# Eight dense destination tiles instead of five in a graph layer's aggregation

### Which function is being tuned?

```python
# x (6250, 256); src, dst (200000,) int32, dst ascending, drawn as floor(6250 * u**2): low rows get most edges
xn = layernorm(x)
h_sparse = maxk(xn @ W_neigh, 32)                       # 32 largest of each row
summed = segment_sum(h_sparse[src], dst, 6250)          # the aggregation
deg = segment_sum(ones, dst, 6250)
x = x + xn @ W_self + summed / max(deg, 1) + mix(xn)    # linear attention, gate of GELU and sigmoid
x = x + ffn(layernorm(x))                               # top half minus one of the rows, 256 -> 1024 -> 256
```

### What was edited?

There are eight dense tiles. The first three turns hold two each: their ten positions are two halves of five, in which 4, 4 and 5 windows are counted in the first three positions, six pieces are summed in the fourth, and two in the fifth, which is the dense tile's. The last two turns are as before, with one dense tile each. The loop over turns becomes two loops, and the places of tiles, tables and windows are worked out per loop. Where a position has more parts than the gathered groups are cut into, a segment of visits is followed by several parts. One buffer (hg_pre) moves into another region.

```diff
...
-    ND = 5
+    TURNS_OF = (3, 2)
+    HALVES = (2, 1)
     PER = 10
+    SUB = tuple(PER // h for h in HALVES)
+    FIRST_N = (0, TURNS_OF[0] * PER)
+    FIRST_DENSE = (0, TURNS_OF[0] * HALVES[0])
+    FIRST_SPARSE = (0, TURNS_OF[0] * HALVES[0] * (SUB[0] - 1))
+    ND = FIRST_DENSE[1] + TURNS_OF[1] * HALVES[1]
...
-    SHARE = [2, 2, 2, 2, 2, 2, 1, 0, 0, 0]
+    SHARE = ((4, 4, 5, 0, 0), (2, 2, 2, 2, 2, 2, 1, 0, 0, 0))
     PIECES = ((0, 7), (7, 14), (14, 20), (20, 26), (26, 32), (32, 38), (38, 44), (44, 50))
-    SUMMED = {7: (0, 1, 2), 8: (3, 4, 5), 9: (6, 7)}
+    SUMMED = ({3: (0, 1, 2, 3, 4, 5), 4: (6, 7)}, {7: (0, 1, 2), 8: (3, 4, 5), 9: (6, 7)})
...
-        def tile_at(i, s):
-
-            return i if s == PER - 1 else i * (PER - 1) + s + ND
-
-        def tile_after(i, s, ahead):
-            return tile_at(i, s + ahead) if s + ahead < PER else tile_at(i + 1, s + ahead - PER)
+        class Place:
+
+
+            def __init__(self, loop, i, s):
+                self.loop, self.i, self.s, self.sub = loop, i, s, SUB[loop]
+                self.r, part = s % self.sub, s // self.sub
+                self.n = i * PER + (s + FIRST_N[loop])
+                self.half = i * (PER // 2) + (s // 2 + FIRST_N[loop] // 2)
+                self.d = i * HALVES[loop] + (part + FIRST_DENSE[loop])
+                share = SHARE[loop]
+                first = sum(share[:self.r])
+                self.windows = range(first, first + share[self.r])
+                self.summed = SUMMED[loop]
+                self.dense = self.r == self.sub - 1
+                self.last = s == PER - 1
+                sparse = (part * (self.sub - 1) + self.r) + (ND + FIRST_SPARSE[loop])
+                self.tile = self.d if self.dense else i * (HALVES[loop] * (self.sub - 1)) + sparse
+
+            def after(self, ahead):
+                s = self.s + ahead
+                return Place(self.loop, self.i, s) if s < PER else Place(self.loop, self.i + 1, s - PER)
 
         def positions(engine, position):
 
 
-            with engine.Fori(0, ND) as i:
-                k = 0
-                for s in range(PER):
-                    position(i * PER + s, i, s, range(k, k + SHARE[s]))
-                    k += SHARE[s]
+            for loop in range(len(TURNS_OF)):
+                with engine.Fori(0, TURNS_OF[loop]) as i:
+                    for s in range(PER):
+                        position(Place(loop, i, s))
...
+                if not at.last:
+                    self.ahead = load(self.engine, n + (1 + T_G1))
+                    if at.dense:
+                        self.end, self.visits = load(self.engine, n + 1), load(self.engine, n + (1 + T_VIS))
...
         def cut(engine, g0, g1, parts):
 
             if parts < 2:
                 return [g0, g1]
             middle = engine.snap((g0 + g1) // 2)
+            first = [engine.snap((g0 + middle) // 2)] if parts > 3 else []
             last = [engine.snap((middle + g1) // 2)] if parts > 2 else []
-            return [g0, middle] + last + [g1]
+            return [g0] + first + [middle] + last + [g1]
+
+        def shared(parts, segments):
+
+            return [parts[len(parts) * m // segments:len(parts) * (m + 1) // segments] for m in range(segments)]
...
-                if s + 1 == min(SUMMED):
+                if at.r + 1 == min(at.summed):
                     with act.If(dense > 0):
                         load_h(0)
                         load_h(1)
-                if s in SUMMED and s < PER - 1:
+                if at.r in at.summed and not at.dense:
                     with act.If(dense > 0):
-                        for q in SUMMED[s]:
-                            act.wait_ge(s_hfree, i * len(PIECES) + (q + 1))
+                        for q in at.summed[at.r]:
+                            act.wait_ge(s_hfree, d * len(PIECES) + (q + 1))
                             load_h(q + 2)
...
                     cuts = cut(pe, g0, g1, len(parts) + len(sums))
-                    for at, (first, end) in enumerate(zip(cuts, cuts[1:])):
+                    segments = len(cuts) - 1
+                    for first, end, counted, rows in zip(cuts, cuts[1:], shared(parts, segments), shared(sums, segments)):
                         with pe.If(end > first):
                             with pe.Fori(first, end) as g:
                                 visit(finals, g, True, total)
-                        if at < len(parts):
-                            count_window(i, *parts[at])
-                        elif at < len(sums):
-                            from_rows(sums[at])
+                        for part_of in counted:
+                            count_window(d, *part_of)
+                        for q in rows:
+                            from_rows(q)
                     visit(finals, g1, False, total)
...
-                if s == min(SUMMED):
-                    pe.wait_ge(s_evac, (i + 1) * NW + 2)
+                if r == min(summed):
+                    pe.wait_ge(s_evac, d * NW + (NW + 2))
                     pe.matmul(dense_sum[:, 0:2], zeros16[:, 0:T], zeros16[:, 0:2], start=True, stop=False, skip_group_check=True)
-                if s in SUMMED:
-                    from_rows(SUMMED[s][0])
+                if r in summed:
+                    from_rows(summed[r][0])
...
                     cuts = cut(dve, g0, g1, len(parts))
-                    for at, (first, end) in enumerate(zip(cuts, cuts[1:])):
+                    for first, end, here in zip(cuts, cuts[1:], shared(parts, len(cuts) - 1)):
                         with dve.If(end > first):
                             with dve.Fori(first, end) as g:
                                 visit(finals, g, at4)
-                        if at < len(parts):
-                            window(i, *parts[at])
+                        for part_of in here:
+                            window(d, *part_of)
                     visit(finals, g1, at4)
...
```

More of the change, by code:

```diff
@@ L102, in build @@
     LW = T + 1
-    SHARE = [2, 2, 2, 2, 2, 2, 1, 0, 0, 0]
+    SHARE = ((4, 4, 5, 0, 0), (2, 2, 2, 2, 2, 2, 1, 0, 0, 0))
     PIECES = ((0, 7), (7, 14), (14, 20), (20, 26), (26, 32), (32, 38), (38, 44), (44, 50))
-    SUMMED = {7: (0, 1, 2), 8: (3, 4, 5), 9: (6, 7)}
+    SUMMED = ({3: (0, 1, 2, 3, 4, 5), 4: (6, 7)}, {7: (0, 1, 2), 8: (3, 4, 5), 9: (6, 7)})
     TURNS = 5
-    assert sum(SHARE) == NW and len(SHARE) == PER and KEYS <= 512 and ND * PER == NT and PER % TURNS == 0 and PER % 2 == 0
+    assert all(sum(share) == NW and len(share) == sub for share, sub in zip(SHARE, SUB))
+    assert KEYS <= 512 and sum(TURNS_OF) * PER == NT and PER % TURNS == 0 and PER % 2 == 0
     assert PIECES[-1][1] == NT and len(PIECES) % 2 == 0
@@ L222, in build @@
         shifted = region_v.take([T, 1])
+        hg_pre = region_v.take([GH, T])
         root, square, halved = region_v.take([T, 1]), region_v.take([T, 1]), region_v.take([T, 1], I32)
@@ L295, in build @@
         hgT = sb("hgT", [GH + 1, T])
-        hg_pre = sb("hg_pre", [GH, T])[:]
         gsT = sb("gsT", [NT + 3, T])
@@ L386, in build @@
         SMALL = 8 * 16
-        SETUP = 24
+        SETUP = 25
         DIGIT = 3
@@ L418, in __init__, with enter @@
                 self.engine, self.end, self.ahead, self.visits = engine, None, None, None
-            def enter(self, n, s):
-                if s == 0:
+            def enter(self, at):
+                n = at.n
+                if at.s == 0:
                     self.end, self.visits = load(self.engine, n), load(self.engine, n + T_VIS)
@@ L425, in enter, with look_ahead @@
                 g0, self.end = self.end, self.ahead
[L426 to L430, removed]
+                return g0, self.end, self.visits + (at.r + 1)
+            def look_ahead(self, at):
+                n = at.n
+                if not at.last:
+                    self.ahead = load(self.engine, n + (1 + T_G1))
+                    if at.dense:
+                        self.end, self.visits = load(self.engine, n + 1), load(self.engine, n + (1 + T_VIS))
         def count_bank(k):
@@ L441, in build, with agg_bank @@
         p_sum, y_sum = bank[5][0:T, 0:C], bank[5][0:T, C:2 * C]
-        def agg_bank(s):
-            return dense_sum if s == PER - 1 else bank[0][0:T, :]
+        def agg_bank(at):
+            return dense_sum if at.dense else bank[0][0:T, :]
         def cut(engine, g0, g1, parts):
@@ L461, in __init__, with look @@
                 self.engine, self.end, self.spans = engine, None, {}
-            def look(self, i, windows):
-                for k in windows:
-                    at = i * NW + (k + T_WIN)
+            def look(self, place):
+                for k in place.windows:
+                    at = place.d * NW + (k + T_WIN)
                     first = load(self.engine, at, 1, NPAIR + NEDGE) if k == 0 else self.end
@@ L486, in load_x, with load_yw @@
             spread(engine, x_all[:, i * XL:(i + 1) * XL, 0:C], x_t[:, i * XL:(i + 1) * XL, :], s_xload[i])
```

(93 more changed lines are left out.)

### Where does the old version spend its time?

How to read it: one execution, slowest core, us unless ns; L and a number is a source line. 1 busy time by engine, 2 the same in 40 slices (tenths; PEclk the granted TensorE clock), 3 DMA queues, 4 the chain that set the end, 5 groups by cost and what they waited for, 6 DMA issues and landing times. The chain is left out here.

```text
span 1857.4 us, 38959 instructions
## 1 busy us (share of the span) xinstructions
PE 1491.7 (80%) x8607; PEld 1104.8 (59%) x8608; DVE 1206.0 (65%) x3828; ACT 433.7 (23%) x970; POOL 1222.9 (66%) x1350
## 2 busy tenths in 40 slices
PE   1698658877777787897878799888899998999971
PEld 0454356454555565675656677666777777778761
DVE  5999985976655333585653368754478744877456
ACT  1354321011111111121211222222223222333210
POOL 2265566777777777677777767777577775777200
PEclk9799868987777788998987899989899999999975
DMA  9122233333333386343438634448444485445764
GB/s 220 46 80 72 64 105 110 98 108 106 109 110 109 111 204 165 100 118 108 118 110 205 168 98 120 117 123 216 129 117 119 119 220 129 120 119 151 178 133 138
DMA packets 150921, 236.26 MB, mean 127 GB/s; under 512 B 26368, under 2 KB 115420, under 8 KB 150780
## 3 DMA queue, kind: packets, MB, share of 16 engines
q0 software_dynamic: 52480, 142.82, 27.3%
q10 hardware_dynamic: 67816, 62.99, 13.1%
q1 hardware_dynamic: 30484, 28.76, 6.4%
HBM read 208.46 MB, written 26.01 MB: 126 GB/s over the span
## 5 line engine op out<-in xcount | busy, mean ns | idle before, releaser
L666 POOL DMA_INDIRECT ring<-rows_d,stage x1088 | 1086.9, 999 | 374.5 <-issue 298.9
L1014 PE MATMUL bank<-ring,region_v 128*125 x1260 | 417.3, 444 | 170.4 <-SPq L565 150.0
L1014 PEld LDWEIGHTS bank<-ring,region_v 128*125 x1260 | 185.2, 147 | 306.5 <-issue 232.3
L1385 DVE SCALAR_TENSOR_TENSOR region_v<-iota,tile_start,dstT 128x500 f16 x315 | 232.0, 739 | 95.4 <-issue 52.5
L1477 DVE TENSOR_SCALAR col_deg<-bank 125x1 f32<-125x1 f32 x50 | 7.9, 158 | 385.8 <-PE bank L1096 365.6
L975 PE MATMUL bank<-region_v 128*125 128x256 f32 x848 | 217.9, 415 | 17.0 <-issue 16.8
L1412 DVE TENSOR_SCALAR region_k<-iota,win_start,region_k 128x500 f16 x622 | 227.6, 407 | 0.6
L1015 PE MATMUL bank<-ones,region_v 128*125 128x2 f16 x1260 | 217.6, 173 | 0.0
L988 PE MATMUL bank<-region_k 128*125 x622 | 194.4, 430 | 17.1 <-DVE region_k L1412 5.6
L968 PEld LDWEIGHTS bank<-region_v 128*128 128x128 f32 x1664 | 196.1, 194 | 2.8
L975 PEld LDWEIGHTS bank<-region_v 128*125 128x125 f32 x848 | 170.7, 207 | 45.2 <-issue 17.5
(11 more groups left out here) (284 smaller groups left out, 1894.3 us busy)
## 6 DMA issues: line engine op xcount, KB each, us to landing
region_k<-rows_d ACTq DMA_DIRECT2D x30, 672.0 KB
ring<-rows_d,stage POOLq DMA_INDIRECT x1088
region_k<-rows_d ACTq DMA_DIRECT2D x10, 784.0 KB
region_v<-xT_d ACTq DMA_DIRECT2D x53, 125.0 KB
xT_d<-region_r ACTq DMA_DIRECT2D x51, 125.0 KB, 2.2
rows_d<-region_r SPq DMA_DIRECT2D x50, 125.0 KB
region_k<-in_x_dram ACTq DMA_DIRECT2D x50, 125.0 KB
yw_d<-region_v ACTq DMA_DIRECT2D x50, 125.0 KB
```

The costliest lines, as they stand in the source:

```text
L666: pool.indirect_dma_start(out=ring[:, c, :], out_offset=None, in_=rows_d, in_offset=bass.IndirectOffsetOnAxis(ap=stage[:, c:c + 1], axis=0 ...
L1014: m = pe.matmul(total, onehot_s, row_s, start=False, stop=False, skip_group_check=True)
L1385: dve.scalar_tensor_tensor(out=part(hot_bytes, HOT, SLOT_HOT, hot, 0, SLOT_HOT).bitcast(F16).rearrange("p (a t) -> p a t", a=GC), in0=iota ...
```

### How long did it take before?

| | |
|---|---|
| median of 3 runs | 1857.58 us (1856.05 to 1859.89) |
| profiled execution, its time and its span | 1859.2 us, 1857.4 us |
| mean granted clock of TensorE | 0.883 |
| TensorE busy | 1491.7 us (80%) |
| VectorE busy | 1206.0 us (65%) |
| GpSimd busy | 1222.9 us (66%) |
| ScalarE busy | 433.7 us (23%) |
| indirect gathers (L666) | 1088, 1086.9 us busy |
| matmuls that count (L988), two per pair of chunks | 622 |
| one-hots for visits (L1385) | 315 |
| matmuls of counts with rows (L1057) | 250 |

### What was expected?

GpSimd's gathers bound the first three turns; afterwards VectorE 790 us, TensorE's extra 150 and loop starts 16 make 956, plus 18, against 1012: -38; last turns -8, some 20 lost in the first turn: 1833 us, range 1800 to 1872.

### What happened to the run time?

New time over old: 1.0117, so slower.

| | us | ratio to before, 95% interval |
|---|---|---|
| before | 1856.81 (1852.79 to 1866.73, 10 runs) | |
| changed | 1880.40 (1871.20 to 1887.64, 10 runs) | 1.0117 (1.0090 to 1.0144) |

The changed kernel is 24 us slower. The prediction was 1833 us, with 1800 to 1872 us as its range.

The account below looks back on a forecast made before the run.

Parts of the forecast that it names:

- the gathers led and would stop leading: First three turns: GpSimd's gathers set the pace, 973 of 1012 us; with eight dense tiles they take 805 us.
- the price of the other positions: First three turns outside six-piece sums: VectorE 10.3 us per position, 0.98 per pair, 0.77 per visit; dense positions 6 us longer.
- the engines' alternation: First three turns: some 18 us more where the engines alternate, on top of 956 us.
- the 20 us: First turn: some 20 us lost, as positions with 38 to 45 pairs tie TensorE to VectorE at a low clock.
- the fourth and fifth turns: Last two turns: they count tiles 6 and 7, not 3 and 4, 14 pairs fewer, -8 us.
- the summing positions: Six positions of the first three turns: TensorE lasts about 19 us longer than VectorE there, some waits for loads included.
- VectorE's part: VectorE's time in a position: 7.9 us blocked plus a 2.4 us tail, 10.3 us, and 0.77 us per visit.
- strongest way to the other side: First three turns: VectorE-led counting and waits for piece loads cost 10 us more per dense tile, about 1880 us; slower 0.26.

### Why was the prediction wrong?

**The main cause.** A dense tile's sum multiplies its counts with all rows, 50 tiles of f16 rows or 6.4 MB, loaded in eight pieces. The change puts this sum into two positions, six pieces in one of them; before, it had three. The DMA queues are then full, at 235 to 239 GB/s with the gathers beside the loads, and TensorE waits for pieces and afterwards works at a lower clock. The six positions with six pieces took 44, 44, 44, 44, 41 and 42 us. With the loads cut to one tile per piece ("small loads" below) they took 167 us in all, not 259, and the kernel 1786.7 us, not 1880.4. The kernel with five dense tiles gains only 17 us by the same cut, to 1840.8. With small loads in both kernels the change is thus a gain of 54 us (2.9%); with the full loads it is a loss of 24 us. With all the work in place, but the same pieces summed in three positions and the counts made in two, the changed kernel took 1838.1 us, 1.1% faster than before.

**Right: the gathers led and would stop leading.** The prediction said that GpSimd's gathers set the pace of the first three turns and that fewer of them would leave room. With 128 fewer, GpSimd's waits for a free slot of the ring rose from 61.8 to 257.4 us, and TensorE's waits for gathered rows fell from 150.0 to 5.2 us.

**Nearly right: the price of the other positions.** For the first three turns the prediction added up 956 us, and allowed 18 us for the engines' alternation and some 20 more for the first turn: 974 to 994 us. In this sum the six positions with six pieces stood at 209 us, so all others at 765 to 785 us. They took 793 us (1052 in all, less 259), and 797 with small loads. That the three turns took 964 us with small loads (377 + 303 + 284) agrees with the sum by luck: there the six positions took 42 us less than priced, and the others 12 to 32 us more. The reason given for the 20 us, a low clock in the first turn, did not come about: the granted clock was 0.96 in that turn, 0.82 before. The prediction put the fourth and fifth turns 8 us down in all; they were 17 us down (219 and 212 us against 228 and 220).

**The step that failed: the summing positions.** The prediction had six of them 19 us longer than VectorE's part, "some waits for their loads" included, and gave no working for the 19. VectorE's part is 10.3 us and 0.77 us per visit, about 5.5 us, so that makes 35 us each, 209 in all. They took 259. The first three turns came out at 1052 us, 58 above the upper 994: 50 of these are the summing positions and 8 the others, and the last two turns gave 9 back. So the 50 us are as large as the whole miss (1880 against 1833). TensorE's work itself was sized high: the positions take 27 to 30 us where the loads are small. What was not worked out is the traffic. The trace before already had it: while it summed, the first of three positions ran with the queues at 0.98 of their time and 241 GB/s,

```profile
1251.00:1281.00 30.00, 26.14 (x162) 20.57 (x161) 13.59 (x42) 7.11 (x15) 22.87 (x25) 0.96 0.98 241
1281.00:1308.00 27.00, 23.40 (x144) 17.82 (x143) 11.16 (x35) 5.77 (x13) 20.81 (x22) 0.94 0.72 191
1308.00:1327.00 19.00, 17.16 (x134) 14.61 (x132) 7.88 (x31) 5.77 (x13) 14.61 (x16) 0.91 0.57 159
```

as these stretches of the kernel before show (columns: TensorE, its weight loads, VectorE, ScalarE and GpSimd busy, granted clock, share of the queues, GB/s). In the changed kernel some 29 gathers of 131 KB and most of the pieces have to pass in one position: 239 GB/s x 41 us is 9.8 MB, 3.8 of gathers and 6.0 of pieces and the position's other transfers. An estimate from 6.4 MB of pieces and 3.8 MB of gathers at 240 GB/s gives 42 us, where 35 were allowed. It is a rough one, since the first pieces start to land just before the position and the last lands after it.

**The waits were mostly bytes, not latency.** With half of each piece loaded, in as many transfers into the same two buffers, the kernel took 1801.7 us: 79 of the 94 us between full and small loads were back. Whether a third buffer, or pieces loaded earlier, would do as well as a third position was not tried; in three of the counting positions the queues stood at 0.30 to 0.42 of their time.

**Named, with its time.** The prediction's strongest way to the other side was that counting led by VectorE and pieces that wait for loads, in two positions and not three, cost 10 us more per dense tile, and the kernel takes about 1880 us. The pieces did cost that: 50 us more than the prediction's sum over six dense tiles, and 92 more than with small loads. The counting did little: the other positions were 8 to 28 us over their price, and a kernel that builds one key one-hot per pair, not two, took 1864.7 us, only 16 us less. In the position looked at TensorE, at 0.61 to 0.74 us a pair, then leads the counting. So the 1880 us came true by one of its two causes; that it hits the measured time to the microsecond is luck.

**Where the gain of the gathers is worth its price.** With small loads in both kernels the first turn is 60 us shorter with two dense tiles, the second 9 us shorter and the third 26 us longer. Before, TensorE waited 89.2, 41.5 and 16.5 us for gathered rows in these turns: this is what fewer gathers can give back, and it shrinks from turn to turn, while each further dense tile costs a full pass over all rows. A turn holds other tiles in the two kernels, so the comparison by turn is rough. That a kernel with two dense tiles in the first turns only would be faster still was not tried.

### What carries over to other kernels?

When work that streams its operands is packed into fewer steps, add up the bytes of those steps, together with what other queues move at that time, and divide by the rate that the trace shows when the queues are full; busy times of the engines do not show it. When an expected gain is lost, cut the suspected bytes in both kernels, old and new: the difference of the differences tells whether the change or only its placement is at fault. Where two engines alternate near their limits, making one cheaper gives only the distance to the other.

### What did the runs show of the hardware?

Here a wait for a load cost more than its length. In the position from 1159 to 1200 us of the changed kernel TensorE waited 8.8 us for pieces; with small loads the same position took 27 us, not 41. The granted clock was 0.83 over the whole position, 0.52 from 1180 to 1185 us and 0.50 from 1194 to 1197 us, which is the lower of the two levels (1.2 GHz, against 2.4 GHz); before both stretches TensorE had stood waiting for pieces, the second time for 4.48 us. Six matmuls of 512 columns took 2.82 us in each of these stretches, 1.52 us at a clock of 1.00 in the same position and 1.47 us in the dense one. With small loads the clock was 1.00 throughout. The six positions lost 92 us against waits of 63.2 us in the whole trace.

GpSimd held its pace under full queues: it issued a gather every 1.25 us between 1175 and 1200 us, while a load of one piece (about 770 KB) took 9.6 us from its second part's issue to the matmuls that used it.
